# A graph-network kernel: hidden state and neighbour sum stored by partition order, and the first blocks' loads requested beside the last strips

## The chip, the cores and the metric

The kernel runs on one core of a Trainium2 chip. A core has five engines that run in parallel and wait for each other through semaphores: TensorE (PE; its weight loads are listed apart as PEld), VectorE (DVE), ScalarE (ACT), GpSimd (POOL) and SyncE (SP). DMAs are requested by SP, ACT and POOL, each with its own queue ("SPq", "ACTq" and "POOLq" in the profile), and are carried by 16 DMA engines. The metric is the device time of one execution in microseconds; lower is better.

## The reference

The inputs are a feature table x of 8192 x 64 and a sparse matrix adj of 8192 x 8192 in float32 (268 MB). Two layers follow each other, each with a residual and a layer normalisation over the 64 features:

```python
# layer 0
Ax = adj @ x
outer = 0.01 * sum(x * Ax, axis=1, keepdims=True)
h = layernorm(x + (1.0 - 0.1 * x - outer))
# layer 1: A is adj without its diagonal, d the diagonal
node_support = concat([(A > 0) @ h, (A < 0) @ h])
edge_output  = gru_cell(node_support, h, edge weights)
hw = h @ W_gat
h_plus, h_minus = (A > 0) @ hw, (A < 0) @ hw
e = leaky_relu(concat([h_plus, h_minus]) @ a)      # one logit per row
att = softmax(where(A > 0, e, -9e15), axis=1)
edge_support = (att * A) @ hw
node_output  = gru_cell(edge_support, h, node weights)
out = layernorm(h + d * edge_output + d * node_output)
# gru_cell: r, z = sigmoid(...); n = tanh(i_n + r * h_n); (1 - z) * n + z * h
```

adj has no negative entries here, and the kernel has a second, full path (class `Full`) for other matrices, which doesn't run on these inputs. Since each row has one logit, its softmax needs only the row's count of entries, and the weighted product A @ h and the unweighted one, (A > 0) @ h, are what the matrix has to be read for.

## The kernel before, in words

The matrix is read twice, in two phases.

Phase one (class `First`) is layer 0. adj is streamed as 256 strips of 128 rows x 2048 columns (1 MB each), requested by SP, through a ring of 8 slots. For each strip PE forms the matching piece of x @ x^T in PSUM (line 635), DVE multiplies the strip by it and sums per row (line 673), and ACT takes the signs and counts them (line 519). After every 32 strips the rows of eight 128-row tiles are normalised; ACT stores them to memory (`store_rows`) and later reads them back in the layout of the second phase (`rows_back`, line 299, a transfer of 256 KB in packets under 512 B). The last group is normalised on DVE (`last_mean`, `last_variance`, `last_rows`) between the phases.

Phase two (class `Fast`) is layer 1, in 16 blocks of 512 rows of adj. A block arrives as 8 units of 2 MB; each unit is four DMAs of 512 KB (`load_unit`, line 251), one for each group of 32 partitions: SP requests groups 0 and 1, ACT groups 2 and 3. Four units fit in the ring's space. POOL clears the diagonal of each unit (line 785). A block has 16 halves. For each half DVE turns the data (a 32x32 transpose into `at`, line 916), ACT makes the mask (line 1035), PE adds the weighted product ("weigh", line 1116) and, from the mask, the unweighted one ("add", line 1128). PE works in 8 pairs: weigh two halves, then add two halves.

The small work for the block before lies between these pieces, at fixed places, so that each engine executes a written-out order (tables `AT` of each engine):

- ACT, ahead of half 1: `weighed_copies` (lines 1045 and 1046), which PE's first weigh of the new block waits for; ahead of half 2: `added_low` (line 1050).
- DVE, ahead of half 4: `added_sum` (line 928), which makes the unweighted sum `sums` with the row index r = 4 m + e along the free axis.
- PE, ahead of pair 1: `small` (line 1145). It forms the logit of each row, and for that loads every fourth column of `sums` as weights, `sums[lo, q:BANK:E]`, four times. Every float32 matmul is two passes, so this is 8 weight loads and 8 matmuls.
- PE, ahead of pairs 2, 3, 4: the transposes `turn_h` and `spread`, and the gate products.
- DVE, ahead of half 13: `update` (lines 969 to 971), whose last operation writes the new state `hT`.
- PE, ahead of pair 6: `back` (line 1178), which turns the state back to rows; its weights are again every fourth column, `hT[:, q:BANK:E]`, 8 loads.
- DVE, ahead of half 15: `residual` (lines 977 to 986), which waits for `back`; ahead of half 16, `variance`.

The first four units of block 0 are requested while phase one still runs. SP requests its groups (0, 1) of unit u as soon as the two strips in that slot have been used. ACT requests its groups (2, 3) with `first_unit`: units 0 and 1 when the last strip, number 255, has landed, and ahead of its sign; units 2 and 3 after that sign.

Of the kernel before, what the change touches and what calls it, by code (L numbers as in the profile page):

```python
# [5 lines left out]
P = 128  # L6
Q = 32
G = P // Q
E = 4
BANK = 512  # L10
D = 64
# [5 lines left out]
ALU = mybir.AluOpType  # L17
# [28 lines left out]
def build_gnn(nc, x, adj, w_gat, a_gat, w_ih_e, w_hh_e, b_ih_e, b_hh_e, w_ih_n, w_hh_n, b_ih_n, b_hh_n, out):  # L46
# [9 lines left out]
    RING = 8  # L56
    TPB = RING // SPT
    LNG = 8
    GROUPS = C // LNG
# [6 lines left out]
    SLOTS = 4  # L66
# [17 lines left out]
    with stack:  # L84
# [69 lines left out]
        y = final[:, 7, 0:4 * D].rearrange("p (b d) -> p b d", d=D)  # L154
        yo = final[:, 7, 4 * D:8 * D].rearrange("p (b d) -> p b d", d=D)
        prob = [prob0, at[:, 2, 2, 0:4 * D].rearrange("p (b d) -> p b d", d=D)]
        ysq = hn[:, 0:4 * D].rearrange("p (b d) -> p b d", d=D)
        cnt = [tr, tz]
        lows = nn

# [165 lines left out]
class First:  # L326
# [154 lines left out]
    def scalar(self, act):  # L481
# [29 lines left out]
        for unit in range(GROUPS * self.UNITS):  # L511
            grp, i = divmod(unit, self.UNITS)
            act.wait_ge(self.s_strip[unit % RING], (unit // RING + 1) * 16)
            if unit == GROUPS * self.UNITS - 1:
                for u in (0, 1):
                    self.first_unit(act, u)
            if unit >= 2:
                act.wait_ge(s["signs_summed"], unit - 1)
            nc.scalar.activation(signs[:, unit % 2, :], ring[:, unit % RING, :], ACT.Sign,  # L519
                                 accum_out=row_signs[:, unit:unit + 1]).then_inc(s["signs_summed"], 1)  # L520
            tile = unit // SPT + 1
            if unit % SPT == 1 and tile < GROUPS * LNG:
                make_pair(tile)
            if grp and i == 14:
                store_rows(act, b, s["ln_done"], grp - 1, b["s_scr"])
            if grp and i == 24:
                act.wait_ge(b["s_scr"], 16 * grp)
                rows_back(act, b, grp - 1, b["s_hk"][(grp - 1) % 2])
        for u in (2, 3):
            self.first_unit(act, u)  # L530
        self.edge_weights(act)
        act.wait_ge(s["diagonal_loaded"], 16 * E)
        nc.scalar.activation(b["dsign"][:, :], b["dnat"][:, :], ACT.Sign).then_inc(b["s_dsign"], 1)
# [33 lines left out]
    def first_unit(self, act, u):  # L567

        strips = self.UNITS * self.b["GROUPS"] - self.b["RING"] + 2 * (u + 1)
        act.wait_ge(self.s["signs_summed"], strips)  # L570
        act.wait_ge(self.s["gram_free"], 2 + strips)
        load_unit(act, self.b, "f_", 0, u, (2, 3))

    def high(self, act, half):

# [218 lines left out]
class Fast:  # L794
# [2 lines left out]

    SEMS = (
        "diagonal_out turned mask_ready weighed_done added_done weighed_copied added_low_copied "
        "weighed_summed summed by_row_ready logits_ready exps_ready probabilities_ready "  # L800
        "probabilities_spread scaled ht_turned ht_ready gates tanh_r_ready tanh_z_ready h_part_ready "
        "new_input_ready new_ready state_ready turned_back y_read rows_used variance_ready "
        "rstd_ready result_ready stored staged_loaded chain")
# [88 lines left out]
    def vector(self, dve):  # L892
# [72 lines left out]
        def update(k, c):  # L965
            dve.wait_ge(s["new_ready"], k + 1)
            dve.wait_ge(s["ht_ready"], (k + 1) * 4)
            dve.wait_ge(s["tanh_z_ready"], k + 1)
            c.after(nc.vector.tensor_tensor(out=hT, in0=hT, in1=nn, op=ALU.subtract))
            c.after(nc.vector.scalar_tensor_tensor(out=tz, in0=tz, scalar=1.0, in1=hT, op0=ALU.add, op1=ALU.mult))  # L970
            nc.vector.scalar_tensor_tensor(out=hT, in0=tz, scalar=0.5, in1=nn, op0=ALU.mult,  # L971
                                           op1=ALU.add).then_inc(s["state_ready"], 1)

        def residual(k, c):
            dve.wait_ge(s["turned_back"], k + 1)
# [46 lines left out]
    def scalar(self, act):  # L1022
# [4 lines left out]
        def sign(k, half, first, last):  # L1027
            n = k * H + half
            act.wait_ge(s["turned"], n + 1)
            if not (first and half < MS):  # L1030
                act.wait_ge(s["added_done"], n - half % 2 - 2)


            cols = slice(RH * Q * (half % 2), RH * Q * (half % 2 + 1))
            nc.scalar.activation(  # L1035
                pair_view(b["mask"], half // 2)[:, :, cols], pair_view(b["at"], half // 2)[:, :, cols].bitcast(U32),
                ACT.Sign, accum_out=b["seen"][:, bass.ds(n, 1)]).then_inc(s["mask_ready"], 1)
            u = 2 * (half // 4 + 2) + half % 2
            if half % 4 >= 2 and (u < U or not last):
                load_unit(act, b, "f_", k + u // U, u % U, (2, 3))  # L1040

        def weighed_copies(k):

# [4 lines left out]
        def added_low(k):  # L1048
            act.wait_ge(s["added_done"], (k + 1) * H)
            nc.scalar.copy(b["lows"][lo, :], ps[hi, ACC_S, :]).then_inc(s["added_low_copied"], 1)  # L1050

        def exps(k):
            act.wait_ge(s["logits_ready"], k + 1)
# [22 lines left out]
            nc.scalar.activation(b["nn"], b["hn"], ACT.Tanh,  # L1076
                                 bias=b["bias"][:, 0, 2:3]).then_inc(s["new_ready"], 1)

        AT = {1: (weighed_copies,), 2: (added_low,), 6: (exps,), 7: (state_in,), 11: (gates,), 12: (new,)}

        def block(k, first, prev, last):
            for half in range(H + 1):
# [15 lines left out]
    def tensor(self, pe):  # L1098
# [41 lines left out]

        def small(k):

            pe.wait_ge(s["summed"], k + 1)
            for q in range(4):
                last = mm(ps[:, HN, q:q + 1], sums[lo, q:BANK:E], b["va"][lo, 0, 0:1], start=True, stop=True)  # L1145
            last.then_inc(s["by_row_ready"], 1)

        def spread(k):
# [25 lines left out]
        def back(k):  # L1174

            pe.wait_ge(s["state_ready"], k + 1)
            for q in range(4):
                last = mm(ps[:, MISC, D * q:D * q + D], b["hT"][:, q:BANK:E], b["two"][:, :],  # L1178
                          start=True, stop=True)
            last.then_inc(s["turned_back"], 1)  # L1180

# [382 lines left out]
```

## Time and profile before

| | before |
|---|---|
| median of 3 runs | 1616.17 us (1613.36 to 1616.25) |
| profiled execution | 1618.01 us |
| its span | 1616.4 us |
| mean granted TensorE clock | 0.977 of full |
| busy: PE / DVE / ACT / POOL | 88% / 85% / 75% / 12% |
| phase one, to the last strip's landing | 0 to 687.8 us |
| first weigh of block 0 | 714.4 us |
| one block in the middle of phase two | 54.2 us |

The profile lists, for every group of instructions, the engine, the source line, the operation and the tiles it writes and reads, and what ended the idle time ahead of it. "PEld L1145" is a weight load of line 1145. A row of the timeline begins with the start and the length in us; "x8" means that eight instructions were merged into it, and the bracket at the end says how long the engine had been idle before and who released it. All times count from the span's start.

### The profile page before, as it was taken

How to read it: one execution, taken by the hardware profiler on the slowest of the kernel's cores; microseconds unless marked ns; L12 is line 12 of the kernel's file. 1: busy time of each engine (PE TensorE's matmuls, PEld its weight loads, DVE VectorE, ACT ScalarE, POOL GpSimd, SP SyncE). 2: the span in 40 equal slices, each digit the busy share in tenths (PEclk: the TensorE clock that was granted, in tenths of full speed). 3: DMA queues.
4: the chain of work that ended last, by engine and by line, in shares of the span. 5: the costliest groups of instructions: out<-in, count | busy, mean ns of one | idle time of the engine just before them, and what ended most of it. 6: DMA issues, size and time to landing. Idle time of an engine off the chain costs nothing.

```text
span 1616.4 us, 20457 instructions
## 1 busy us (share of the span) xinstructions
PE 1422.6 (88%) x5814; PEld 787.6 (49%) x5814; DVE 1369.9 (85%) x1303; ACT 1204.6 (75%) x1443; POOL 198.3 (12%) x259
## 2 busy tenths in 40 slices
PE   7888888888888888639999999999999999999994
PEld 5555555555555555414444444444444444444442
DVE  6999999999999999758888888888888888889882
ACT  7898888888888888647676677667766776677661
POOL 3000010101010101021111111111111111111100
PEclk9999999999999999959999999999999999999996
DMA  8999999999999999999999999999999999999950
GB/s 272 417 422 422 408 421 408 422 408 422 410 422 410 422 407 422 334 235 345 330 318 312 292 334 306 313 308 327 307 307 293 331 308 303 312 327 304 310 183 8
DMA packets 199358, 548.10 MB, mean 339 GB/s; under 512 B 28832, under 2 KB 34736, under 8 KB 166560
## 3 DMA queue, kind: packets, MB, share of 16 engines
q1 hardware_dynamic: 118112, 405.87, 69.4%
q10 hardware_dynamic: 79872, 138.95, 28.5%
q0 software_dynamic: 1344, 2.99, 0.6%
q14 instruction: 24, 0.20, 0.0%
q8 instruction: 6, 0.10, 0.0%
HBM read 543.56 MB, written 4.19 MB: 339 GB/s over the span
## 4 chain that ended last, share of the span: by engine, by line
PE 44%; DMA 23%; DVE 20%; issue 10%; ACT 2%; DVEq 1%; ACTq 0%; POOL 0%; POOLq 0%; SPq 0%
DMA ring<-in_adj 22%; PE ps L1116 22%; DVE ps L673 14%; PE ps L1128 12%; DVE at L916 2%; PE ps L1164 2%; PE ps L1145 2%; PE ps L1178 2%; PE ps L635 1%; PE ps L1159 1%; PE ps L1169 1%; ACT mask L1035 1%; DMA final<-in_x 1%; ACT final L1046 1%; DVE final L986 0%
## 5 line engine op out<-in xcount | busy, mean ns | idle before, releaser
L1035 ACT ACTIVATE mask<-at 128x2048 fp32r<-128x2048 uint32 x256 | 488.9, 1911 | 260.1 <-DVE at L916 259.8
L916 DVE STREAM_TRANSPOSE at<-ring 128x2048 f32<-128x2048 f32 x256 | 580.1, 2295 | 103.2 <-PE ps L1116 68.7
L635 PE MATMUL ps<-mask,parts 128*128 128x512 f32 x2048 | 542.6, 407 | 117.4 <-DVE ps L673 110.9
L673 DVE SCALAR_TENSOR_TENSOR ps<-ring,ps 128x2048 f32<-128x2048 f32 x256 | 586.4, 2299 | 56.9 <-DMA ring<-in_adj 39.1
L519 ACT ACTIVATE at<-ring 128x2048 bf16<-128x2048 f32 x256 | 488.5, 1909 | 86.2 <-DMA ring<-in_adj 77.5
L1116 PE MATMUL ps<-at,hk 128*64 128x512 f32 x2048 | 472.8, 604 | 45.5 <-DVE at L916 35.3
L635 PEld LDWEIGHTS ps<-mask,parts 128*128 128x128 f32 x2048 | 365.7, 188 | 294.3 <-DVE ps L673 223.0
L1116 PEld LDWEIGHTS ps<-at,hk 128*64 128x64 f32 x2048 | 139.1, 138 | 303.9 <-issue 294.8
L1128 PE MATMUL ps<-mask,parts 128*128 128x512 f32 x1024 | 270.2, 406 | 2.4 <-issue 1.6
L1128 PEld LDWEIGHTS ps<-mask,parts 128*128 128x128 f32 x1024 | 182.2, 188 | 140.4 <-issue 83.3
L785 POOL TENSOR_TENSOR ring<-ring,not_diag 128x256 f32<-128x256 f32 x128 | 94.9, 742 | 746.8 <-DMA ring<-in_adj 729.0
L436 POOL TENSOR_TENSOR at<-at,lsum 128x512 f32<-128x512 f32 x7 | 7.3, 1043 | 435.9 <-DVE lsum L690 435.9
L1035 ACT ACTIVATION_READ_ACCUMULATOR mask<-at (+1 forms) x256 | 47.8, 187 | 0.0
L519 ACT ACTIVATION_READ_ACCUMULATOR at<-ring 128x1 f32 x256 | 47.7, 187 | 0.0
L673 DVE DVE_READ_ACCUMULATOR ps<-ring,ps (+1 forms) x256 | 36.2, 141 | 0.0
L1164 PE MATMUL ps<-final,w_edge 128*64 128x512 f32 x64 | 36.0, 645 | 0.0
L1165 PE MATMUL ps<-final,w_node 128*64 128x512 f32 x64 | 36.0, 645 | 0.0
L1145 PEld LDWEIGHTS ps<-va,final 64*128 64x128 f32 x128 | 31.0, 324 | 7.1 <-issue 5.3
L1178 PEld LDWEIGHTS ps<-two,final 128*128 128x128 f32 x128 | 31.1, 324 | 5.7 <-DVE final L971 5.1
L1145 PE MATMUL ps<-va,final 64*128 64x1 f32 x128 | 32.4, 371 | 1.4 <-DVE final L928 1.4
L1178 PE MATMUL ps<-two,final 128*128 128x64 f32 x128 | 29.9, 379 | 3.6 <-DVE final L971 3.6
L962 DVE SCALAR_TENSOR_TENSOR final<-final 128x512 f32<-128x512 f32 x16 | 11.6, 722 | 24.5 <-ACT final L1068 19.1
(155 smaller groups left out, 632.8 us busy)
## 6 DMA issues: line engine op xcount, KB each, us to landing
ring<-in_adj SPq DMA_DIRECT2D x256, 1024.0 KB, 17.7
ring<-in_adj SPq DMA_DIRECT2D x256, 512.0 KB, 9.8
ring<-in_adj ACTq DMA_DIRECT2D x256, 512.0 KB, 10.8
stage<-h_rows POOLq DMA_DIRECT2D x16, 128.0 KB, 7.3
out<-final SPq DMA_DIRECT2D x16, 128.0 KB, 9.5
h_rows<-final ACTq DMA_DIRECT2D x7, 256.0 KB, 9.5
hk<-h_rows ACTq DMA_DIRECT2D x7, 256.0 KB, 24.2
final<-in_x ACTq DMA_DIRECT2D x2, 512.0 KB, 7.6
```

Source lines behind the costliest of these rows:

```text
L519: nc.scalar.activation(signs[:, unit % 2, :], ring[:, unit % RING, :], ACT.Sign, accum_out=row_signs[:, unit:unit + 1]).then_inc(s["signs_ ...
L635: last = nc.tensor.matmul(ps[:, 4 * (n % 2) + i, :], pair[:, t % 2, e, :], x2[:, cols], start=e == 0, stop=e == 1)
L673: nc.vector.scalar_tensor_tensor(out=gram, in0=ring[:, i % RING, :], scalar=1.0, in1=gram, op0=ALU.mult, op1=ALU.mult, accum_out=flat[:, b ...
L785: return nc.gpsimd.tensor_tensor(out=diag, in0=diag, in1=b["not_diag"][:, bass.ds(k + (U // 2 - 1 - u // 2), 1), :].to_broadcast([P, RH, Q ...
L916: nc.vector.transpose(to.rearrange("p c (f q) -> p f c q", q=Q), raw[:, :, 2 * HC * (pair % 2):2 * HC * (pair % 2 + 1), :]).then_inc(s["tu ...
L1035: nc.scalar.activation(pair_view(b["mask"], half // 2)[:, :, cols], pair_view(b["at"], half // 2)[:, :, cols].bitcast(U32), ACT.Sign, accu ...
L1116: last = mm(o, h[:, c, :], b["at"][:, half % 4, cl, :], start=c < 2, stop=c >= H * HC - 2)
L1128: last = mm(ps[:, ACC_S, :], parts[:, c, :], b["mask"][:, half % MS, cl, :], start=c == 0, stop=c == H * HC - 1)
L1145: last = mm(ps[:, HN, q:q + 1], sums[lo, q:BANK:E], b["va"][lo, 0, 0:1], start=True, stop=True)
L1164: mm(ps[lo, bank, :], b["w_edge"][:, t, :], sums, start=True, stop=True)
L1165: mm(ps[hi, bank, :], b["w_node"][:, t, :], wsum, start=True, stop=True, skip_group_check=True).then_inc(s["gates"], 1)
L1178: last = mm(ps[:, MISC, D * q:D * q + D], b["hT"][:, q:BANK:E], b["two"][:, :], start=True, stop=True)
```

## The change

Five edits, all in phase two or at the seam of the phases.

1. The state is written in partition order. `update`'s last operation writes `hT` with column e * 128 + m instead of 4 m + e (its inputs stay in row order), and `back` then loads 128 adjacent columns as weights.
2. The same for the sum: a new ACT step, `by_row`, ahead of half 4, copies `sums` (64 x 512) to `hn` in partition order and counts the semaphore `sums_by_row`; `small` waits for that instead of `summed`, and loads 128 adjacent columns of `hn`.
3. The squares of the variance go to `tr` instead of `hn`, since `hn` is now in use early in the next block.
4. ACT requests its halves of units 0, 1 and 2 after the signs of strips 251, 253 and 255, and that of unit 3 behind these.
5. ACT requests group 3 before group 2.

```diff
-        ysq = hn[:, 0:4 * D].rearrange("p (b d) -> p b d", d=D)
+        ysq = tr[:, 0:4 * D].rearrange("p (b d) -> p b d", d=D)
...
             act.wait_ge(self.s_strip[unit % RING], (unit // RING + 1) * 16)
-            if unit == GROUPS * self.UNITS - 1:
-                for u in (0, 1):
-                    self.first_unit(act, u)
             if unit >= 2:
                 act.wait_ge(s["signs_summed"], unit - 1)
...
-        for u in (2, 3):
-            self.first_unit(act, u)
+            done = unit - (GROUPS * self.UNITS - RING)
+            if done in (3, 5, 7):
+                self.first_unit(act, done // 2 - 1)
+        self.first_unit(act, b["SLOTS"] - 1)
...
-        load_unit(act, self.b, "f_", 0, u, (2, 3))
+        load_unit(act, self.b, "f_", 0, u, (3, 2))
...
-            nc.vector.scalar_tensor_tensor(out=hT, in0=tz, scalar=0.5, in1=nn, op0=ALU.mult,
-                                           op1=ALU.add).then_inc(s["state_ready"], 1)
+            nc.vector.scalar_tensor_tensor(
+                out=hT.rearrange("p (e m) -> p m e", e=E), in0=tz.rearrange("p (m e) -> p m e", e=E), scalar=0.5,
+                in1=nn.rearrange("p (m e) -> p m e", e=E), op0=ALU.mult, op1=ALU.add).then_inc(s["state_ready"], 1)
...
+        def by_row(k):
+
+            act.wait_ge(s["summed"], k + 1)
+            nc.scalar.copy(b["hn"][lo, :].rearrange("p (e m) -> p m e", e=E),
+                           b["sums"][0][lo, :].rearrange("p (m e) -> p m e", e=E)).then_inc(s["sums_by_row"], 1)
...
-        AT = {1: (weighed_copies,), 2: (added_low,), 6: (exps,), 7: (state_in,), 11: (gates,), 12: (new,)}
+        AT = {1: (weighed_copies,), 2: (added_low,), 4: (by_row,), 6: (exps,), 7: (state_in,), 11: (gates,), 12: (new,)}
...
-            pe.wait_ge(s["summed"], k + 1)
+            pe.wait_ge(s["sums_by_row"], k + 1)
             for q in range(4):
-                last = mm(ps[:, HN, q:q + 1], sums[lo, q:BANK:E], b["va"][lo, 0, 0:1], start=True, stop=True)
+                last = mm(ps[:, HN, q:q + 1], b["hn"][lo, P * q:P * q + P], b["va"][lo, 0, 0:1], start=True, stop=True)
...
-                last = mm(ps[:, MISC, D * q:D * q + D], b["hT"][:, q:BANK:E], b["two"][:, :],
+                last = mm(ps[:, MISC, D * q:D * q + D], b["hT"][:, P * q:P * q + P], b["two"][:, :],
```

On ScalarE at the end of phase one (L519 or L516 is a strip's sign, the L251 DMAs are the requests for the first units, L562 or L561 the weight copies behind them), before:

```order
L503 CAST parts<-mask 64x128
L519 ACTIVATE at<-ring 128x2048 x5
L251 DMA ring<-in_adj 32x8x512 x4
L519 ACTIVATE at<-ring 128x2048
L251 DMA ring<-in_adj 32x8x512 x4
L562 COPY w_edge<-wie 64x128
```

and now:

```order
L503 CAST parts<-mask 64x128
L516 ACTIVATE at<-ring 128x2048 x2
L251 DMA ring<-in_adj 32x8x512 x2
L516 ACTIVATE at<-ring 128x2048 x2
L251 DMA ring<-in_adj 32x8x512 x2
L516 ACTIVATE at<-ring 128x2048 x2
L251 DMA ring<-in_adj 32x8x512 x4
L561 COPY w_edge<-wie 64x128
```

The requests of units 0 and 1 moved ahead of the signs of the last strips, and those of unit 2 stay right behind the last sign.

On ScalarE in the loop of phase two, from half 3 on (L1035 or L1036 is the mask of a half, L251 its requests, L1054 or L1061 the exponentials), before:

```order
L1035 ACTIVATE mask,seen<-at 128x8x256
L251 ISA
L251 DMA ring<-in_adj 32x8x512
L251 ISA
L251 DMA ring<-in_adj 32x8x512
L1029 REGISTER_ALU
L1035 ISA
L1035 ACTIVATE mask,seen<-at 128x8x256
L1029 REGISTER_ALU
L1035 ISA
L1035 ACTIVATE mask,seen<-at 128x8x256
L1054 ACTIVATE co<-co 128x4x2
```

and now:

```order
L1036 ACTIVATE mask,seen<-at 128x8x256
L251 ISA
L251 DMA ring<-in_adj 32x8x512
L251 ISA
L251 DMA ring<-in_adj 32x8x512
L1056 COPY final<-final 64x128x4
L1030 REGISTER_ALU
L1036 ISA
L1036 ACTIVATE mask,seen<-at 128x8x256
L1030 REGISTER_ALU
L1036 ISA
L1036 ACTIVATE mask,seen<-at 128x8x256
```

One instruction was added, the copy L1056, behind the requests of half 3 and ahead of the mask of half 4. On PE nothing changed its place.

## Rows read from the trace of the kernel before

**Rows 1.** The page, busy time of each engine.
```profile
PE 1422.6 (88%) x5814; PEld 787.6 (49%) x5814; DVE 1369.9 (85%) x1303; ACT 1204.6 (75%) x1443; POOL 198.3 (12%) x259
```
**Rows 2.** Waits from 790 to 1560 us: total, times, longest.
```profile
DVE at L916 <- PE ps L1116: 65.1, 55, 2.5
...
PE ps L1116 <- ACT final L1046: 10.2, 14, 0.9
DVE final L977 <- PE ps L1178: 8.8, 13, 0.7
```
**Rows 3.** Timeline, 1003 to 1045 us, across one block boundary.
```profile
1015.32 2.31 DVE L916 STREAM_TRANSPOSE at<-ring 128x2048 f32<-128x2048 f32 x1 [2.38 <-PE ps L1116]
...
1018.96 0.69 DVE L971 SCALAR_TENSOR_TENSOR final<-final 128x512 f32<-128x512 f32 x1
...
1022.54 1.94 PEld L1178 LDWEIGHTS ps<-two,final 128*128 128x128 f32 x8
...
1024.75 0.42 DVE L977 TENSOR_TENSOR final<-ps,dnat 128x256 f32<-128x256 f32 x1 [0.68 <-PE ps L1178]
...
1030.58 8.89 DVE L916 STREAM_TRANSPOSE at<-ring 128x2048 f32<-128x2048 f32 x4 [0.51 <-issue]
...
1035.71 0.58 ACT L1046 COPY final<-ps 64x512 f32<-64x512 f32 x1
...
1036.42 3.65 PE L1116 MATMUL ps<-at,hk 128*64 128x512 f32 x16 [0.54 <-ACT final L1046]
```
**Rows 4.** The same timeline, around PE's small products.
```profile
1040.60 1.90 ACT L1035 ACTIVATE mask<-at 128x2048 fp32r<-128x2048 uint32 x1
...
1042.14 1.94 PEld L1145 LDWEIGHTS ps<-va,final 64*128 64x128 f32 x8 [0.35 <-issue]
...
1044.10 0.20 PEld L1116 LDWEIGHTS ps<-at,hk 128*64 128x64 f32 x4
```
**Rows 5.** Timeline of weight loads near 18 us: 128 adjacent columns, float32.
```profile
18.46 0.29 PEld L602 LDWEIGHTS ps<-a,at 64*128 64x128 f32 x2 [0.81 <-ACT at L544]
```
**Rows 6.** Lines 501 (reads every fourth column) and 562: ns min/median/max.
```profile
L501 ACT CAST parts<-mask x64: 397/402/414, 20.8 to 665.3; 128x128 fp32r<-128x128 f32 x64
...
L562 ACT COPY w_edge<-wie x1: 297/297/297, 701.1 to 701.1; 64x128 f32<-64x128 f32 x1
```
**Rows 7.** Timeline, 655 to 775 us, the seam of the phases.
```profile
668.85 1.91 ACT L519 ACTIVATE at<-ring 128x2048 bf16<-128x2048 f32 x1 [0.20 <-DMA ring<-in_adj]
...
674.61 1.91 ACT L519 ACTIVATE at<-ring 128x2048 bf16<-128x2048 f32 x1 [1.03 <-DMA ring<-in_adj]
...
687.76 1.84 ACTq L251 DMA_DIRECT2D ring<-in_adj  x4
...
691.69 0.19 DVE L688 TENSOR_REDUCE lsum<-at 128x8 f32<-128x32 f32 x1 [1.37 <-ACT at L519]
...
711.18 0.72 POOL L785 TENSOR_TENSOR ring<-ring,not_diag 128x256 f32<-128x256 f32 x1 [6.18 <-DMA ring<-in_adj]
...
714.40 6.13 PE L1116 MATMUL ps<-at,hk 128*64 128x512 f32 x16 [35.07 <-DVE at L916]
```
**Rows 8.** Windows: engines' busy us (count), granted clock, DMA share, GB/s.
```profile
680.00:690.00 10.00, 0.00 (x0) 0.00 (x0) 4.39 (x3) 2.35 (x3) 0.00 (x0) 0.59 1.06 189
690.00:698.00 8.00, 0.00 (x0) 0.00 (x0) 4.55 (x12) 1.65 (x2) 0.00 (x0) 0.50 1.07 213
698.00:704.00 6.00, 0.00 (x0) 0.00 (x0) 0.49 (x1) 2.84 (x7) 1.32 (x2) 0.50 1.05 342
```
**Rows 9.** ACT's DMA queue, 676 to 682 us: packets, MB, share of 16 engines.
```profile
q10 hardware_dynamic: 313, 0.08, 12.8%
```
**Rows 10.** The same queue, 682 to 687 us.
```profile
q10 hardware_dynamic: 33, 0.01, 1.3%
```
**Rows 11.** Timeline of the tail behind the last block.
```profile
1583.27 2.02 PE L1145 MATMUL ps<-va,final 64*128 64x1 f32 x8 [1.39 <-DVE final L928]
...
1600.51 2.13 PE L1178 MATMUL ps<-two,final 128*128 128x64 f32 x8 [3.58 <-DVE final L971]
```

More of the change, by code:

```diff
@@ L799 @@
         "diagonal_out turned mask_ready weighed_done added_done weighed_copied added_low_copied "
-        "weighed_summed summed by_row_ready logits_ready exps_ready probabilities_ready "
+        "weighed_summed summed sums_by_row by_row_ready logits_ready exps_ready probabilities_ready "
         "probabilities_spread scaled ht_turned ht_ready gates tanh_r_ready tanh_z_ready h_part_ready "
@@ L1039, in sign @@
             if half % 4 >= 2 and (u < U or not last):
-                load_unit(act, b, "f_", k + u // U, u % U, (2, 3))
+                load_unit(act, b, "f_", k + u // U, u % U, (3, 2))
         def weighed_copies(k):
```

## The prediction, made before the changed kernel ran

> **What bounds the kernel now.** I read the page first: PE is busy 88% of the span and DVE 85% [rows 1]. That is an average over two phases, so I went on to the waits in the middle of phase two. There DVE waits for PE (65.1 us in 55 waits), and PE hardly waits for anybody: 10.2 us in 14 waits for ACT's copies at a block's start [rows 2]. So phase two is paced by PE, with one exception per block. The timeline across a boundary shows the exception. DVE's turn at 1015.32 had waited for PE's weigh. From there DVE is busy until it waits 0.68 us for `back` at 1024.75. After that DVE is late: turn 15, the variance and turn 0 of the next block (from 1030.58) follow each other, ACT's mask and copies follow the turn (1035.71), and PE's first weigh waits 0.54 us for them at 1036.42 [rows 3]. Per block the path is thus PE up to `back`, then DVE and ACT, then PE again. In both places the second-latest engine is less than 1 us behind the latest.
>
> Between the phases lies a hole. The last strip lands at 687.8, PE's first weigh starts at 714.40 after 35.07 us of idleness, and what ends the wait is unit 1, which POOL receives at 711.18 [rows 7]. The windows say why it comes so late: from 680 to 690, with only SP's halves (groups 0 and 1) and the tail of the strips in flight, 189 GB/s were moved at a DMA share of 1.06; from 698 to 704, when both queues had work, 342 GB/s at the same share [rows 8]. ACT's halves were requested only at 687.76 [rows 7].
>
> **Back (edit 1).** The 8 strided weight loads take 1.94 us [rows 3], 0.243 each. Two loads of 128 adjacent float32 columns took 0.29 us with their start-up [rows 5], so eight take at most 1.16; without seven of the start-ups, at an estimated 0.11 apart, 0.9. I take 1.0: PE is 0.9 us faster. DVE had waited 0.68 for it, a mean of 8.8/13 = 0.68 over the phase [rows 2], and behind DVE the chain to PE's next weigh is without a gap. So 0.65 us per block arrive; the rest turns into a longer wait of PE for ACT. With 14 such boundaries: -9.1 us.
>
> That holds if the scattered write in `update` costs nothing over its 0.69 us [rows 3]. No row shows a scattered write. The nearest one is a scattered read: ACT reading every fourth of 512 columns takes 0.402 us for 128 elements, against 0.297 for 128 adjacent ones [rows 6], 0.82 ns more per element. For 512 elements that is 0.42 us, and it would leave 0.23 of the 0.65. The other end is zero (below zero is excluded: the operation already runs on adjacent elements). Since what is scattered is written and not fetched, I take zero, and keep 0.42 for the range.
>
> **Small (edit 2).** Its 8 loads shrink in the same way, from 1.96 us (1042.14 to the next weigh's load at 1044.10 [rows 4]) to about 0.95. But `small` now waits for a copy that stands on ACT behind the mask of half 3. That mask runs from 1040.60 to 1042.50 [rows 4], and ACT had no idle time since its copies at 1035.71. The copy of 64 x 512 from SBUF costs 0.58 at least (the same shape from PSUM, [rows 3]); from 0.297 for 128 elements [rows 6] and the mask's 1.90/2048 = 0.93 ns per element [rows 4] I get 0.297 + 384 x 0.93 = 0.65. With scattered writes at the price of scattered reads it is 1.07. So the copy ends at 1042.50 + 0.65 = 1043.15, PE begins about 0.1 later instead of at 1042.14, and reaches the weigh at 1043.25 + 0.95 = 1044.20 instead of 1044.10: the whole gain of the faster loads goes into the new wait, +0.1 us per block, bounds -0.1 and +0.75. 14 blocks: +1.4 us. Behind PE's wait stand weigh and add of halves 2 and 3, and for these DVE's turn 6 waits; it moves with them. On ACT the mask of half 4 comes 0.65 later, but PE needs it only one pair (5.6 us) later. The requests of half 3 stand ahead of the copy and aren't delayed.
>
> **Edit 3** exchanges one buffer for another of the same size, and ACT writes `tr` only ten halves later: 0. **Edit 5** exchanges two groups of the same unit; all four must have landed before POOL starts. I take 0, with +-1 us for the run of the seam, since the landing of a unit depends on the last DMA only.
>
> **The seam (edit 4).** The request of unit 0 moves from 687.76 to behind the sign at 668.85, that of unit 1 to behind 674.61 [rows 7]. The 19 and 13 us are not all gain. ACT's DMA queue still carries the rows that were read back, in small packets: 313 packets from 676 to 682 [rows 9] and the last 33 from 682 to 687 [rows 10]. If that queue is served in order, the two halves start to flow at about 682, not at 669. From there both queues have work and I take the 342 GB/s of [rows 8]. ACT's halves of units 0 and 1 are 1 MB each; at half of the rate, 171 GB/s, they need 12 us, so unit 1 has landed at about 695. Meanwhile the last strip shares the DMA engines with them, and I let it land 1.5 us later, at 689.3. The sign of strip 255 no longer stands behind ACT's requests, for which DVE had waited 1.37 us at 691.69 [rows 7]. DVE then needs, from the strip's landing: 691.69 - 687.76 - 1.37 = 2.6 us for the strip's own sum, and 4.4 for the last group's small operations (the twelve DVE operations from 690 to 698 are busy 4.55 us [rows 8]), to 696.3; then turn 0, the last rows and turn 1, 2 x 2.31 + 0.7 = 5.3 us, to 701.6. PE starts at about 702 instead of 714.4. The data isn't the last any more, DVE is. Gain 12.4, rounded to 12. Bounds: the strip lands 3 us later still and the units with it (gain 9), or the halves flow from 669 on and relieve the strips (gain 17). If ACT's queue robs the strips of engine time as fast as it adds some, the gain shrinks to 3.
>
> **The tail** behind the last block is one chain. `back` loses 0.95 of its 2.13 us; `small` loses 1.0 of 2.02 [rows 11] and gains the copy and a hop, 0.75. Together -1.2.
>
> **Sum**, made against the profiled execution: 1618.0 - 9.1 + 1.4 - 12 - 1.2 = 1597.1. The median of the runs was 1.8 below that execution, so 1595.3; forecast 1595.
>
> **Rivals.** (B) Scattered writes cost what scattered reads cost. Then a block gains 0.65 - 0.42 = 0.23 at `back` and loses 0.1 + 0.42 = 0.52 at `small`: +0.29 x 14 = +4.1; the tail gives -0.4. 1616.2 - 12 + 4.1 - 0.4 = 1608. For it speaks that PE's and ACT's strided reads are both slower [rows 3, 6], against it that only reads are shown.
>
> The Trainium skill (SBUF — State Buffer, section "Door 1: The DMA port swizzle") says that SBUF has lines of 16 bytes, and that each access which crosses to a new line pays. It makes no exception for writes. The strided reads of this trace, one float32 per 16 bytes, agree with it; the writes of this change are 512 bytes apart, so by the rule every one pays, and the time would be that of rival B. By the rows alone writes are open.
>
> (C) The seam gives 3 us instead of 12, because the strips 252 to 255 are slowed by ACT's halves and the last group's chain starts that much later. 1595 + 9 = 1604. For it: the DMA share is already 1.06 from 680 to 690 [rows 8]. Against it: at the same share 342 GB/s were moved when both queues had halves of units.
>
> (D) Slower than before: the copy `by_row` is the new bound of every block. Each microsecond of it beyond 0.65 is 1 us of PE's waiting per block, so from 0.65 + 21/14 = 2.15 us on it eats all gains. At 2.5 us the time is 1595 + 14 x 1.85 = 1621. Against it: no row has a 512-element operation on ACT of over 0.8 us, and it would need four times the slope of [rows 6].
>
> (E) Nothing to be measured: B and C together, 1608 + 9 = 1617.
>
> **How the numbers follow.** Forecast 0.46 (its own range 1588 to 1600), B 0.27, C 0.18, D 0.04, E 0.05. 0.2% or 3.2 us is about what a measurement of this kernel can tell from no change. Faster by more: the forecast, B and C, 0.91; within: E, 0.05; slower: D, 0.04. The range reaches down to the seam gain of 17 with the rest as forecast, with a little of it left out, 1588, and up past B, 1610; beyond lie D, E and parts of B and C.
>
> **What would show it.** Right: 8 loads of line 1152 (`small`) and of line 1185 (`back`) in 0.85 to 1.15 us instead of 1.94; the wait of DVE's residual for `back` gone, that of PE's first weigh for ACT up by 0.2; PE waiting about 1.1 us for line 1056 at `small`; line 1056 at 0.65 us and the third operation of `update` (now line 971) still at 0.69; PE's first weigh at about 702; the windows from 682 on at over 300 GB/s. Blocks in the middle 0.5 us shorter than 54.2. Wrong: line 1056 above 1 us and the update above 1.1 (rival B); the last strip landing after 693 (rival C); or a DVE wait for POOL at turn 9 or 13, which would mean that DMAs pace the blocks and the faster PE isn't seen.

## The result: 5.7 us faster, and 0.2 us above the range

| | before | after |
|---|---|---|
| median, measured beside each other | 1615.9 us (10 runs, 1613.4 to 1618.2) | 1610.2 us (10 runs, 1606.8 to 1614.3) |
| ratio after / before | | 0.9966 (95% interval 0.9957 to 0.9976) |
| profiled execution, span | 1618.0, 1616.4 us | 1606.8, 1605.2 us |
| first weigh of block 0 | 714.4 us | 700.8 us |
| typical block in the middle | 54.2 to 54.6 us | 54.1 to 54.7 us |

The change is faster, as forecast, but by 5.7 us and not by the 20.9 of the forecast's sum. The profiled execution of after is the lowest of its ten and that of before near the highest of its own, so their difference (11.2 us) is larger than that of the medians. I compare stretches inside the profiles, and totals by the ratios.

The page of after, busy time of each engine, and its group for the products of `small` (busy us and mean ns, then idle time before them and its releaser):

```profile
PE 1394.3 (87%) x5814; PEld 760.0 (47%) x5814; DVE 1372.0 (85%) x1303; ACT 1217.6 (76%) x1459; POOL 198.3 (12%) x259
...
L1152 PE MATMUL ps<-va,final 64*128 64x1 f32 x128 | 17.2, 253 | 22.2 <-ACT final L1056 22.2
```

PE has 28.3 us less work than in [rows 1], which is what the adjacent loads had promised, but most of it has become waiting: 22.2 us for the new copy. The waits of after, 780 to 1550 us (total, times, longest):

```profile
DVE at L915 <- PE ps L1123: 67.4, 54, 2.4
...
PE ps L1152 <- ACT final L1056: 19.3, 14, 1.4
...
PE ps L1123 <- ACT final L1047: 16.5, 14, 1.6
...
DVE at L915 <- POOL ring L784: 4.8, 4, 2.5
```

Against [rows 2] the residual's wait for `back` (8.8 us) is gone, PE waits 6.3 us more for the copies at a block's start, and 19.3 us for line 1056, which is 1.4 in each of 14 blocks. DVE still waits for PE, not for the data.

The timeline of after across the same boundary as [rows 3, 4]:

```profile
1007.10 2.31 DVE L915 STREAM_TRANSPOSE at<-ring 128x2048 f32<-128x2048 f32 x1 [2.38 <-PE ps L1123]
...
1010.75 1.08 DVE L971 SCALAR_TENSOR_TENSOR final<-final 128x512 f32<-128x512 f32 x1
...
1014.33 1.08 PEld L1185 LDWEIGHTS ps<-two,final 128*128 128x128 f32 x8
...
1016.07 0.38 DVE L978 TENSOR_TENSOR final<-ps,dnat 128x256 f32<-128x256 f32 x1
...
1027.83 3.65 PE L1123 MATMUL ps<-at,hk 128*64 128x512 f32 x16 [1.04 <-ACT final L1047]
...
1032.01 1.91 ACT L1036 ACTIVATE mask<-at 128x2048 fp32r<-128x2048 uint32 x1
...
1033.90 1.06 ACT L1056 COPY final<-final 64x512 f32<-64x512 f32 x1
1035.02 0.96 PEld L1152 LDWEIGHTS ps<-va,final 64*128 64x128 f32 x8 [1.83 <-ACT final L1056]
1035.02 1.05 PE L1152 MATMUL ps<-va,final 64*128 64x1 f32 x8 [1.41 <-ACT final L1056]
...
1036.00 3.65 PE L1123 MATMUL ps<-at,hk 128*64 128x512 f32 x16
```

Read it in two stretches. From DVE's turn 12 to the block's first weigh it took 1036.42 - 1015.32 = 21.10 us before and takes 1027.83 - 1007.10 = 20.73 now: 0.37 gained. From that weigh to the weigh behind `small` it took 1044.10 - 1036.42 = 7.68 and takes 1036.00 - 1027.83 = 8.17: 0.49 lost. A block is 0.12 longer, where it should have become 0.55 shorter. Both scattered writes have grown. Their groups by line (ns min/median/max):

```profile
L971 DVE SCALAR_TENSOR_TENSOR final<-final x16: 1032/1078/1079, 791.9 to 1589.3; 128x512 f32<-128x512 f32 x16
```
```profile
L1056 ACT COPY final<-final x16: 1052/1057/1085, 758.6 to 1574.1; 64x512 f32<-64x512 f32 x16
```

The update's last operation took 0.69 us with adjacent writes [rows 3] and takes 1.08; the copy, estimated at 0.65, takes 1.06. No run has this copy with both sides adjacent, so its 0.65 stays an estimate.

The seam of after, timeline from 655 us (compare [rows 7]):

```profile
658.36 0.38 ACTq L299 DMA_DIRECT2D hk<-h_rows  x1
...
666.24 0.84 ACTq L251 DMA_DIRECT2D ring<-in_adj  x2
...
671.83 4.37 ACTq L251 DMA_DIRECT2D ring<-in_adj  x2
...
683.99 1.91 ACT L516 ACTIVATE at<-ring 128x2048 bf16<-128x2048 f32 x1 [4.30 <-DMA ring<-in_adj]
...
686.68 0.19 DVE L687 TENSOR_REDUCE lsum<-at 128x8 f32<-128x32 f32 x1
...
691.50 0.73 POOL L784 TENSOR_TENSOR ring<-ring,not_diag 128x256 f32<-128x256 f32 x1 [67.73 <-DMA ring<-in_adj]
...
697.55 0.72 POOL L784 TENSOR_TENSOR ring<-ring,not_diag 128x256 f32<-128x256 f32 x1 [3.73 <-DMA ring<-in_adj]
698.31 6.70 DVE L915 STREAM_TRANSPOSE at<-ring 128x2048 f32<-128x2048 f32 x3 [3.09 <-POOL ring L784]
...
700.76 5.26 PE L1123 MATMUL ps<-at,hk 128*64 128x512 f32 x16 [24.28 <-DVE at L915]
...
712.36 6.70 DVE L915 STREAM_TRANSPOSE at<-ring 128x2048 f32<-128x2048 f32 x3 [3.92 <-POOL ring L784]
...
714.73 3.65 PE L1123 MATMUL ps<-at,hk 128*64 128x512 f32 x16 [1.04 <-DVE at L915]
```

Unit 1 reaches POOL at 697.55 instead of 711.18, and that is what the first weigh waits for, through DVE (3.09 us). The last of its four DMAs to land is ACT's second, of group 2, at 697.0; SP's two had landed by 689.6. But behind the first pairs DVE waits again, 3.92 us for unit 3 at 712.36. Windows of after in the seam (columns as in [rows 8]):

```profile
676.00:680.00 4.00, 0.49 (x3) 0.05 (x1) 2.12 (x1) 2.00 (x2) 0.00 (x0) 1.00 1.07 168
680.00:684.00 4.00, 0.00 (x0) 0.00 (x0) 0.24 (x2) 0.01 (x1) 0.00 (x0) 0.52 1.05 250
684.00:688.00 4.00, 0.00 (x0) 0.00 (x0) 3.57 (x6) 2.00 (x2) 0.00 (x0) 0.50 1.05 354
688.00:692.00 4.00, 0.00 (x0) 0.00 (x0) 3.02 (x7) 1.85 (x6) 0.50 (x1) 0.50 1.06 368
```

### The profile page after: what moved, and what is told of

Same layout as the page of the kernel before. It is cut to its first block, busy times and chain, and to the rows that moved or that the text cites. A ratio compares the mean times of both kernels' runs of the same rounds, so it can differ in the third digit from the quotient of the medians.

```text
span 1605.2 us, 20474 instructions
## 1 busy us (share of the span) xinstructions
PE 1394.3 (87%) x5814; PEld 760.0 (47%) x5814; DVE 1372.0 (85%) x1303; ACT 1217.6 (76%) x1459; POOL 198.3 (12%) x259
## 2 busy tenths in 40 slices
DMA packets 199358, 548.10 MB, mean 341 GB/s; under 512 B 28832, under 2 KB 34736, under 8 KB 166560
## 4 chain that ended last, share of the span: by engine, by line
PE 32%; DVE 26%; DMA 23%; issue 14%; ACT 3%; DVEq 1%; ACTq 0%; POOL 0%; POOLq 0%; SPq 0%
DMA ring<-in_adj 22%; PE ps L1123 17%; DVE ps L672 16%; PE ps L1135 8%; DVE at L915 5%; PE ps L1171 2%; PE ps L634 1%; PE ps L1166 1%; PE ps L1152 1%; ACT final L1056 1%; PE ps L1176 1%; ACT mask L1036 1%; DVE final L969 1%; DVE final L968 1%; DMA final<-in_x 1%
## 5 line engine op out<-in xcount | busy, mean ns | idle before, releaser
L1036 ACT ACTIVATE mask<-at 128x2048 fp32r<-128x2048 uint32 x256 | 488.8, 1910 | 251.0 <-DVE at L915 250.6
L516 ACT ACTIVATE at<-ring 128x2048 bf16<-128x2048 f32 x256 | 488.5, 1908 | 79.8 <-DMA ring<-in_adj 77.7
L1036 ACT ACTIVATION_READ_ACCUMULATOR mask<-at (+1 forms) x256 | 47.8, 187 | 0.0
L516 ACT ACTIVATION_READ_ACCUMULATOR at<-ring 128x1 f32 x256 | 47.8, 187 | 0.0
L1152 PE MATMUL ps<-va,final 64*128 64x1 f32 x128 | 17.2, 253 | 22.2 <-ACT final L1056 22.2
L1152 PEld LDWEIGHTS ps<-va,final 64*128 64x128 f32 x128 | 15.9, 191 | 29.0 <-ACT final L1056 29.0
L503 ACT CAST parts<-mask 64x128 fp32r<-64x128 f32 x64 | 26.8, 418 | 1.5
L502 ACT CAST parts<-mask 64x128 fp32r<-64x128 f32 x64 | 26.5, 414 | 1.5
## 6 DMA issues: line engine op xcount, KB each, us to landing
out<-final SPq DMA_DIRECT2D x16, 128.0 KB, 10.1
```

Of the source, the lines that this page charges most:

```text
L503: nc.scalar.copy(to[hi, 1, :], x2[lo, cols].bitcast(F32)).then_inc(s["pair_ready"], 1)
L1036: nc.scalar.activation(pair_view(b["mask"], half // 2)[:, :, cols], pair_view(b["at"], half // 2)[:, :, cols].bitcast(U32), ACT.Sign, accu ...
L1152: last = mm(ps[:, HN, q:q + 1], b["hn"][lo, P * q:P * q + P], b["va"][lo, 0, 0:1], start=True, stop=True)
```

## The experiments

Twelve kernels ran, each timed against before (medians 1615.2 to 1615.7 us). The first five take the change apart.

**The seam alone** (edits 4 and 5 put into before):

```diff
+            done = unit - (GROUPS * self.UNITS - RING)
+            if done in (3, 5, 7):
+                self.first_unit(act, done // 2 - 1)
+        self.first_unit(act, b["SLOTS"] - 1)
```

> Edits 4 and 5 alone (ACT's first requests beside the last strips, group 3 ahead of 2); the layouts are those of before. Theory S (the seam's gain is partly given back): PE's first weigh starts 10 to 12 us earlier relative to the last strip's schedule, but blocks 1 to 3 are then paced by DMAs (DVE waits for POOL, 12 us there in the changed kernel against 7.5 before), so 6 to 7 us stay: 1609. Theory L (the whole loss lies in the layouts): 12 us stay: 1604.

Measured: 1609.8 us, ratio 0.9965 (0.9953 to 0.9977). The seam is the whole gain of the change, 5.7 us by the ratio, and it is half of what I expected. To take the profiles' drift out I measure from the request of the last rows (line 299 on ACT's queue). To PE's first weigh it is 53.1 us on the mean of the four profiles without edit 4 (before, and the three experiments with layouts only; 52.7 to 53.4), and 42.7 of five with it (42.3 to 43.3): 10.4 us earlier. From there to block 0's `small` it is 55.3 us without (54.6 to 56.0) and 58.7 with (58.0 to 59.1): 3.4 us are given back in block 0. Like against like it is 4.4 (the seam alone against before, but with a clock drop at 730.6 us in it) and 3.2 (after against the layouts alone). The next block gives back more: from `small` to `small` it took 56.3 us in after and 54.6 in the layouts alone, with no clock drop in either, and DVE waited 6.1 us for units in it, against 4.0. 10.4 - 3.4 - 1.7 = 5.3, near the 5.7 of the runs.

**The layouts alone** (edits 1 to 3, of which the writes are the lines that matter):

```diff
+                out=hT.rearrange("p (e m) -> p m e", e=E), in0=tz.rearrange("p (m e) -> p m e", e=E), scalar=0.5,
...
+            nc.scalar.copy(b["hn"][lo, :].rearrange("p (e m) -> p m e", e=E),
+                           b["sums"][0][lo, :].rearrange("p (m e) -> p m e", e=E)).then_inc(s["sums_by_row"], 1)
```

> Edits 1, 2 and 3 alone, ACT's first requests and the groups' order as before. Theory S: scattered writes (+0.4 us each in the copy and in the update) cancel the faster weight loads, block by block; with 1 us from the tail: 1615, within 2 us of before. Theory L: the layouts cost 6 us: 1622.

Measured: 1614.4 us, ratio 1.0004 (0.9993 to 1.0016). Nothing that can be told from zero. The forecast's -7.7 is excluded; rival B's +4.1 for the blocks and -0.4 for the tail, +3.7 together, lie 1 us above the interval too.

**Back alone** (edit 1):

```diff
-                last = mm(ps[:, MISC, D * q:D * q + D], b["hT"][:, q:BANK:E], b["two"][:, :],
+                last = mm(ps[:, MISC, D * q:D * q + D], b["hT"][:, P * q:P * q + P], b["two"][:, :],
```

> Edit 1 alone: the update writes the state in partition order, and back loads adjacent columns; small as before. Theory S: per block 0.68 us of DVE's wait less 0.39 of slower update, 0.29 x 14 = 4, and 0.7 in the tail: 1611. Theory L (the update's longer time costs all): 1616 or above.

Measured: 1611.9 us, ratio 0.9986 (0.9973 to 0.9998), 2 us faster with an interval from 0.3 to 4.4. Its waits show what the saved time turns into (before: 10.2 us, [rows 2]):

```profile
PE ps L1118 <- ACT final L1048: 15.6, 14, 1.4
```

**Small alone** (edits 2 and 3):

```diff
-            pe.wait_ge(s["summed"], k + 1)
+            pe.wait_ge(s["sums_by_row"], k + 1)
-                last = mm(ps[:, HN, q:q + 1], sums[lo, q:BANK:E], b["va"][lo, 0, 0:1], start=True, stop=True)
+                last = mm(ps[:, HN, q:q + 1], b["hn"][lo, P * q:P * q + P], b["va"][lo, 0, 0:1], start=True, stop=True)
```

> Edits 2 and 3 alone: the copy by_row on ACT, and small loads adjacent columns; the state as before. Theory S: PE reaches the weigh behind small 0.45 us later in each block, since it waits 1.4 us for a copy of 1.06 us and saves 0.98: 14 x 0.45 = 6: 1622. If the wait for ACT cost nothing, the faster loads would give 0.98 x 14: 1602.

Measured: 1623.8 us, ratio 1.0056 (1.0042 to 1.0070), 9 us slower. Its waits from 780 to 1550 us:

```profile
PE ps L1151 <- ACT final L1055: 19.2, 14, 1.4
...
DVE final L977 <- PE ps L1184: 9.5, 14, 0.7
```

Each of the 14 blocks pays 1.4 us of waiting for loads that are 1 us shorter, and 14 x 0.49 = 6.9 us are the larger part of the 9. Singly the edits make -2 and +9, together they make 0, and intervals of some 2 us each don't cover that. In the profiles the blocks without a clock drop (last section) took 54.4 us on the mean in before, 53.9 with back alone, 54.8 with small alone and 54.3 with both: there the two add up. So what doesn't add up lies outside the regular block; the clock drops are a candidate, but with one profile of each kernel this stays open.

**The order of groups** (edit 5 undone in after):

```diff
-                load_unit(act, b, "f_", k + u // U, u % U, (3, 2))
+                load_unit(act, b, "f_", k + u // U, u % U, (2, 3))
```

> The changed kernel with ACT requesting group 2 ahead of group 3 again (edit 5 undone, all the rest kept). Theory S: the order of two groups of one unit moves nothing: 1610, within 2 us. If the order matters for the DMAs that pace the first blocks: several us off in either direction.

Measured: 1611.7 us, ratio 0.9983 (0.9974 to 0.9992) against 0.9966 (0.9957 to 0.9976) with it. The intervals overlap: the order is worth 0 to 3 us, and this does not tell it from nothing.

**Which side of the copy costs.** The same copy and update, but walked so that the writes are adjacent and the reads 16 bytes apart:

```diff
-            nc.scalar.copy(b["hn"][lo, :].rearrange("p (e m) -> p m e", e=E),
-                           b["sums"][0][lo, :].rearrange("p (m e) -> p m e", e=E)).then_inc(s["sums_by_row"], 1)
+            nc.scalar.copy(b["hn"][lo, :].rearrange("p (e m) -> p e m", e=E),
+                           b["sums"][0][lo, :].rearrange("p (m e) -> p e m", e=E)).then_inc(s["sums_by_row"], 1)
```

> The changed kernel with both permuting operations turned round: the copy by_row and the update write adjacent elements and read every fourth one (16 bytes apart) instead of reading adjacent ones and writing 512 bytes apart. Theory S1 (each float32 of its own costs the same read or written): both stay at 1.05 to 1.1 us, the time at 1610. Theory S2 (only the far write is dear): 0.65 and 0.7 us, each block 0.4 + 0.4 us shorter: 1600.

Measured: 1615.7 us, ratio 1.0001 (0.9985 to 1.0017). The copy and the update, by line:

```profile
L1056 ACT COPY final<-final x16: 1075/1080/1092, 760.0 to 1580.3; 64x512 f32<-64x512 f32 x16
```
```profile
L971 DVE SCALAR_TENSOR_TENSOR final<-final x16: 1057/1195/1207, 793.5 to 1596.8; 128x512 f32<-128x512 f32 x16
```

The copy costs 1.08 us with one side adjacent as with the other (1.06). For this copy a scattered read and a scattered write have one price. The update is dearer this way (1.20 against 1.08), having two reads to scatter and one write. The kernel was expected at 1610; the dearer update explains at most 14 x 0.12 = 1.7 of the 5.5 us beyond that, and the rest is open.

**The copy on another engine.** It is moved from ACT to POOL, behind the diagonal of unit 2 (counted from 0):

```diff
+                if prev is not None and u == 2:
+                    by_row(prev)
-        AT = {1: (weighed_copies,), 2: (added_low,), 4: (by_row,), 6: (exps,), 7: (state_in,), 11: (gates,), 12: (new,)}
+        AT = {1: (weighed_copies,), 2: (added_low,), 6: (exps,), 7: (state_in,), 11: (gates,), 12: (new,)}
```

> The changed kernel with the copy by_row on POOL, which is idle 88% of the span, placed between units 2 and 3 of a block, instead of on ACT behind the mask of half 3. Theory S (small's faster loads were eaten by the wait for ACT, 1.4 us a block): the sum is ready at about W + 3.6 (W is PE's first weigh), the copy takes 1 to 1.5 us, PE reaches small at W + 5.7 and doesn't wait; each block is 1.3 us shorter: 1592. Theory R (PE isn't the bound any more once it is faster; DVE or DMAs are): 1605 or more.

Measured: 1591.4 us, ratio 0.9845 (0.9829 to 0.9860): 25 us faster than before, 19 than after. The copy costs more (POOL takes 1.16 us), but nobody waits for it. The waits show the next bound, DVE for the units:

```profile
DVE at L925 <- POOL ring L784: 56.7, 29, 3.0
...
DVE at L925 <- PE ps L1127: 2.0, 5, 0.7
```

**No copy and no scatter at all.** The rows are dealt to partitions as r = 128 e + p everywhere, so that both orders are one; the price is that x, h and out move in packets of 256 bytes instead of 1 KB:

```diff
-    eng.dma_start(h_rows(b, grp).rearrange("(k p e) d -> p k (e d)", p=P, e=E),
+    eng.dma_start(h_rows(b, grp).rearrange("(k e p) d -> p k e d", p=P, e=E),
```

> The seam as in the changed kernel, no copy by_row and no scattered write: instead the rows of a block are given to the partitions as r = 128 e + p everywhere (loads of x, strips, diagonal, stored rows, output), so that every 128 columns that PE loads are adjacent anyway. The price is DMA packets of 256 bytes instead of 1 KB for x, the stored rows, the staged rows and the output. Theory S: each block saves 0.65 us at back and 0.98 at small; against the seam alone (1610) 14 x 1.6 = 23 less and 2 in the tail, 1 to 3 us more at the start: 1587. If the small packets disturb the loads of adj: 1600 or more.

Measured: 1612.2 us, ratio 0.9980 (0.9963 to 0.9997); 1587 was expected, a clear miss. `small` waits for no copy any more, yet DVE waits for units as nowhere else; the DMA section of its page shows packets, and per queue the median us from issue to landing:

```profile
DVE at L915 <- POOL ring L784: 82.2, 36, 7.1
```
```profile
DMA packets 217022, 548.10 MB, mean 340 GB/s; under 512 B 52384, under 2 KB 52400, under 8 KB 184224
...
ring<-in_adj SPq DMA_DIRECT2D x256, 512.0 KB, 11.0
ring<-in_adj ACTq DMA_DIRECT2D x256, 512.0 KB, 12.2
```

The packets grew from 199358 in after to 217022, and a transfer of `out` took 14.7 us instead of 10.1 (12.0 in the kernel with the copy on POOL and in the one with it one half earlier). SP's loads landed after 11.0 us, where the other profiles have 9.5 to 10.0; the 12.2 of ACT's loads is no sign, since the fast kernels show 12.1 and 12.2. `small` and the way to the weigh behind it take 6.70 us as in the fast kernels, so what PE saved came back as waits for units, the longest 7.1 us, and during two such waits the clock fell (last section). That the small packets are what made the units late is the likeliest reading, and no run tests it apart from the rest of the new dealing.

**The rows read back earlier.** Two kernels request the last rows five strips earlier, once with the seam alone and once with the copy on POOL:

```diff
-            if grp and i == 24:
+            if grp and i == 19:
```

> Edits 4 and 5 alone, as in the seam-only kernel (1610), and the request for the rows to be read back five strips earlier in every group (after strip 19 of 32 instead of 24), so that its small packets have left ACT's queue by about 672. Theory Q (ACT's halves stand behind these packets in their queue): they flow 10 us earlier, unit 1 has landed before DVE asks for it, and PE's first weigh comes 4 to 6 us earlier, counted from the old place of the request; of this the DMAs of the first block take a part back: 1606. Theory N (no such queueing): as the seam-only kernel, 1610.

> The kernel with the copy on POOL (1591), and the rows read back five strips earlier as in the run before this one. Theory Q: 2 to 4 us less, 1588. Theory N: 1591.

Measured: 1608.3 us, ratio 0.9948 (0.9934 to 0.9961), against 0.9965 for the seam alone; and 1588.7 us, ratio 0.9833 (0.9817 to 0.9849), against 0.9845. Neither is told from its neighbour. The first weigh started at 703.0 us, where the seam alone had 702.7, and DVE waited 3.32 us for unit 1, where it had waited 3.26. ACT's halves did stand behind the rows, as the forecast had it: in the seam alone ACT's first request for unit 0 landed 20.5 us after its issue, and with the rows sent earlier 14.5; the first one for unit 1 landed at 690.3 instead of 693.7. But the last DMA of unit 1 (ACT's second) landed at 699.2 with the earlier rows and at 699.0 without, so the rows in front are not what sets unit 1's landing.

**The copy one half earlier.** It stays on ACT, one place ahead, before the mask of half 3 instead of behind it:

```diff
-        AT = {1: (weighed_copies,), 2: (added_low,), 4: (by_row,), 6: (exps,), 7: (state_in,), 11: (gates,), 12: (new,)}
+        AT = {1: (weighed_copies,), 2: (added_low,), 3: (by_row,), 6: (exps,), 7: (state_in,), 11: (gates,), 12: (new,)}
```

> The changed kernel with by_row one place earlier in ACT's table: ahead of the mask of half 3 instead of half 4, the same copy on the same engine. Theory S (what costs is that the copy stands behind a mask of 1.9 us, not the copy): it ends at about W + 5.3, before PE asks at W + 5.7, PE doesn't wait, and each block is 1.3 us shorter: 1592. Theory R: the mask of half 3 and the requests of its unit come 1 us later, and the tight units give the time back: 1600 or more.

Measured: 1589.1 us, ratio 0.9828 (0.9812 to 0.9844). One number in a table is worth 21 us over after. Its timeline across a boundary:

```profile
1023.69 3.65 PE L1123 MATMUL ps<-at,hk 128*64 128x512 f32 x16 [1.17 <-ACT final L1047]
...
1027.87 1.14 ACT L1056 COPY final<-final 64x512 f32<-64x512 f32 x1
...
1028.79 1.92 ACT L1036 ACTIVATE mask<-at 128x2048 fp32r<-128x2048 uint32 x1
1029.43 0.96 PEld L1152 LDWEIGHTS ps<-va,final 64*128 64x128 f32 x8 [0.36 <-ACT final L1056]
...
1030.41 3.65 PE L1123 MATMUL ps<-at,hk 128*64 128x512 f32 x16
...
1032.79 2.31 DVE L915 STREAM_TRANSPOSE at<-ring 128x2048 f32<-128x2048 f32 x1 [2.37 <-POOL ring L784]
```

The copy is as dear as in after (1.14), but ends before PE needs it. From weigh to weigh it is 1030.41 - 1023.69 = 6.72 us, 1.45 less than in after; the medians over the blocks say the same, 6.71 and 8.16. From the `small` of block 1 to that of block 14 the profiles took 710.5 us in after and 692.0 here. Of these 18.5 us, 3.4 are two clock drops that after had and this kernel hadn't; 15.1 remain of 13 x 1.45 = 18.9, since now DVE waits for units (last row), as with the copy on POOL: 55.4 us in 29 waits.

**Back undone in the POOL version** (its write and its loads as in before):

```diff
-                last = mm(ps[:, MISC, D * q:D * q + D], b["hT"][:, P * q:P * q + P], b["two"][:, :],
+                last = mm(ps[:, MISC, D * q:D * q + D], b["hT"][:, q:BANK:E], b["two"][:, :],
```

> The kernel with the copy on POOL (1591), with edit 1 undone: the update writes the state in row order, and back loads every fourth column. Theory S: back is worth what it was alone, 3 to 5 us: 1595. If the chain through DVE is what bounds once small is fast, the scattered update costs as much as back saves: 1591.

Measured: 1593.4 us, ratio 0.9870 (0.9855 to 0.9885) against 0.9845 (0.9829 to 0.9860): back is worth about 4 us there by the ratios, 2 by the medians, and the intervals overlap a little.

## Why the prediction was wrong, step by step

- **The step that failed** is "Since what is scattered is written and not fetched, I take zero". Scattered writes cost what scattered reads cost: +0.39 us for the update (estimated end 0.42) and 1.06 for the copy (estimated end 1.07), and the kernel that swaps the sides shows the same. So rival B's mechanism held, with 0.27 given to it and 0.46 to the forecast. The estimate from [rows 6] was right to 0.03 us; I had worked it out and set it aside on an argument that no row supported. The Trainium skill (SBUF — State Buffer, section "Door 1: The DMA port swizzle") says that each access that crosses to a new 16-byte line pays, and makes no exception for writes; by that rule both sides cost, and the runs agree: 1.06 us with the writes scattered, 1.08 with the reads.
- **Back**: the loads shrank to 1.08 us (forecast 1.0), and the residual's wait went. 0.37 us per block arrived instead of 0.65; B's own figure was 0.23.
- **Small**: the loads shrank to 0.96 (forecast 0.95). 0.49 us per block was lost instead of 0.1; B's figure was 0.52. Together the two were to give -7.7 us and B made them +4.1; measured were 0.6 us (-1 to +2.6). So B had the cause and the sign of a block, +0.12 us in the two stretches, but not its size of 0.29: `back` kept more than B gave it. The place of the wait and its cause (the copy behind a mask of 1.91 us) were as predicted.
- **The seam**: the sum had 12 us. PE starts 10.4 us earlier, so that term was mis-sized by 1.6. What was missing is the next wait: PE reached the data of units 2 and 3 before they had landed, and 3.4 us went back within block 0 and about 1.7 in the next. Together 5.3 by the profiles, 5.7 by the run of the seam alone (3.7 to 7.6). Only the start had been followed, not the blocks behind it. The step "the data isn't the last any more, DVE is" was wrong too: the first weigh waited for turn 1, and that one 3.09 us for unit 1. ACT's halves began to flow at about 679, forecast 682, and the rate was right from 684 on, 354 to 368 GB/s against 342. But from 680 to 684, with the last strip still in flight, it was 250, and unit 1 landed 38.7 us after the request of the last rows, where the forecast had 34. The low rates before, 189 and 213 [rows 8], are those in which one half of the partitions was loaded nearly alone: first 0 to 63, for SP, and from 691 on 64 to 127, for ACT. It isn't the single queue: in phase one SP's queue alone moved 416 GB/s, with strips over all 128 partitions (100 to 300 us). By the Trainium skill (same section) bit 6 of the partition number chooses one half of the 16 ports, so that such loads reach 8 of them; the trace agrees, with 189 and 213 GB/s against 342 to 368.
- **Rival C** (the strips slowed by ACT's halves) didn't come. From the request of the last rows to the landing of the last strip it was 687.76 - 660.96 = 26.8 us in before; in after it was 683.99 - 658.36 = 25.6.
- **The tail** was forecast at -1.2; `small` there went from 2.02 to 1.05 us and `back` from 2.13 to 1.10 [rows 11], at the price of the copy, 1.06 plus the hop. From the last sum (`added_sum`) to the end it took 33.8 us before and 31.8 now. Part of these 2 us is a clock that was low at other places of the tail, so the tail's own size is not known.
- **The sum put right**: seam -5.7, layouts +0.6, together -5.1; measured -5.5 (ratio 0.9966). Terms and total agree within their intervals.

What stays open: why ACT's second DMA of unit 1 lands last, 4.7 us behind its first, and no earlier when the rows ahead of it on the queue are gone; and why the two layouts cost more singly than together in the runs, while their blocks add up.

## What to carry to other kernels

A layout change moves the strided access, it doesn't remove it: price the scattered side like a scattered read, at the end where no wait hides it. What a new step costs is set by the place in its engine's order more than by its length: the same copy cost PE 1.4 us of waiting behind a mask and none ahead of it, 21 us over the kernel. And when a start is moved forward, follow the data of the pieces behind it too, since they must come earlier as well.

## What was not expected of the hardware

**The clock drops for about 3.5 us in some blocks, and makes the spread between them.** Most blocks took 54.1 to 54.7 us, but a few took 55.7 to 56.3, in before as in after, at other places each time (before: at 880 and 1208 us; after: 817 and 1252). Before's timeline shows one, in the weigh behind `small`, and the windows give the granted clock (columns as in [rows 8]):

```profile
877.54 1.94 PEld L1145 LDWEIGHTS ps<-va,final 64*128 64x128 f32 x8 [0.35 <-issue]
...
879.50 5.35 PE L1116 MATMUL ps<-at,hk 128*64 128x512 f32 x16
```
```profile
879.00:880.00 1.00, 1.00 (x5) 0.68 (x7) 1.00 (x1) 0.95 (x2) 0.00 (x0) 0.93 1.05 356
880.00:881.00 1.00, 1.00 (x6) 0.30 (x4) 0.97 (x3) 0.00 (x0) 0.00 (x0) 0.50 1.07 350
...
883.00:884.00 1.00, 1.00 (x6) 0.29 (x4) 0.00 (x0) 0.11 (x2) 0.25 (x1) 0.86 1.05 344
```

PE had loaded strided weights for one-column matmuls for 1.94 us before the clock fell from 2.4 to 1.2 GHz; the weigh took 5.35 us instead of 3.65, so such a block costs 1.7 us. The profile of back alone had three such drops in the blocks and before two. The four kernels in which `small` is short and PE isn't held up by the copy (the three with the copy on POOL, and the one with it one half earlier) had none between 735 and 1555 us. It isn't the short `small` alone that spares them, though: the kernel without a copy has it too, and its clock fell at 843 and 956 us for 6.8 us each, during PE waits of 5.2 and 2.2 us. What starts a drop is not settled by these runs.

**POOL makes DVE's plain addition wait.** Line 922, 64 x 512 with adjacent operands, takes 0.69 us in most blocks of after, and 1.10 in one. ACT's scattered copy runs beside it in every block and isn't the cause; here are two blocks, the first with 0.69:

```profile
814.95 0.69 DVE L922 TENSOR_TENSOR final<-final 64x512 f32<-64x512 f32 x1
814.98 1.05 ACT L1056 COPY final<-final 64x512 f32<-64x512 f32 x1
```
```profile
1033.69 0.73 POOL L784 TENSOR_TENSOR ring<-ring,not_diag 128x256 f32<-128x256 f32 x1 [4.92 <-DMA ring<-in_adj]
...
1033.87 1.10 DVE L922 TENSOR_TENSOR final<-final 64x512 f32<-64x512 f32 x1
1033.90 1.06 ACT L1056 COPY final<-final 64x512 f32<-64x512 f32 x1
```

In the second POOL was clearing a diagonal when the addition began, and the addition ended 0.55 us after POOL, at 1034.97. Before, which has no such copy, shows it too: the addition at 823.67 took 0.88 us, having begun while POOL worked from 823.28 to 824.00, and ended 0.55 us after that. So do all the slow ones (0.80 us and more) of the layouts alone, of the groups in the old order and of the swapped sides: each began under POOL's instruction and ended 0.55 us behind it. The other way round POOL waits: its diagonal at 1525.58, begun 0.12 us after an addition, took 1.16 us instead of 0.73. In the block shown PE isn't delayed by it, since `small` waits for the copy and not for the addition.
